# A branch prefetch hint at the head of each engine's loops in a mixture-of-experts and attention kernel

### Which function is being tuned?

```python
x = x + 0.5 * ffn(layernorm(x))      # 8 experts, each token goes to the one its gate picks
x = x + attn(layernorm(x))           # causal, 16 heads of 8 channels, with a LoRA term in both projections
x = x + 0.5 * ffn(layernorm(x))      # the same experts again

# ffn: logits = (x @ wg_red.T) @ unit(wg).T ; e = argmax(softmax(logits)) ; score = max(softmax(logits))
#      out = score * (gelu(x @ w1[e] + b1[e]) @ w2[e] + b2[e])       # 128 -> 512 -> 128
# attn: softmax(q @ k.T / sqrt(8), causal) @ v, then the output projection
```

### What was edited?

Each of the three helpers that write a loop now gives the loop the engine that it runs on and `hint_back_edge=True`.

```diff
 def tile_steps(eng, step):                 # experts: VectorE, ScalarE, TensorE
-            with eng.Fori(FIRST // RING, LAST // RING) as turn:
+            with nc.Fori(FIRST // RING, LAST // RING, engines=[eng.engine], hint_back_edge=True) as turn:
                 for r in range(RING):
                     step(turn * RING + r, r, turn)
...
 def quads(eng, quad):                      # attention: GpSimd, SyncE
-            with eng.Fori(0, B - 1) as b:
+            with nc.Fori(0, B - 1, engines=[eng.engine], hint_back_edge=True) as b:
                 for r in range(QUADS):
                     quad(b, r, b * QUADS + r)
...
 def score_steps(eng, step, head, tail):    # attention: VectorE, ScalarE, TensorE
-            with eng.Fori(0, B - 1) as b:
+            with nc.Fori(0, B - 1, engines=[eng.engine], hint_back_edge=True) as b:
                 for g in range(head, head + BATCH_STEPS):
                     at(b, g)
```

### What does the profiler show before the change?

One profiled execution on the slowest core, in us unless ns is written; L12 is line 12 of the kernel. 1 busy time (PEld: TensorE's weight loads), 2 busy tenths in 40 slices (PEclk: granted clock), 3 DMA queues, 4 the chain that ended last, 5 costly groups with the idle time before them and its releaser, 6 DMA issues.

```text
span 888.8 us, 22476 instructions
## 1 busy us (share of the span) xinstructions
PE 704.4 (79%) x7424; PEld 418.0 (47%) x7425; DVE 580.8 (65%) x1376; ACT 451.8 (51%) x814; POOL 346.8 (39%) x559
## 2 busy tenths in 40 slices
PE   1838888837375999998999899999998865578786
PEld 1727777625121344433344333344433465477775
DVE  5473333375278799996999889999993094533332
ACT  1204444314251777776777577877778721144343
POOL 5025777523262223332223322223333230266675
PEclk9999999958575899997999989999999985599999
DMA  9681222131875011110111110111100032212220
GB/s 285 118 214 54 64 65 62 33 90 54 276 267 192 3 45 45 46 47 4 44 45 46 47 38 12 43 45 45 46 4 4 1 96 67 56 53 65 63 71 14
DMA packets 65628, 63.82 MB, mean 72 GB/s; under 512 B 9122, under 2 KB 53019, under 8 KB 65532
## 3 DMA queue, kind: packets, MB, share of 16 engines
q1 hardware_dynamic: 59292, 49.80, 19.9%
q0 software_dynamic: 6240, 12.74, 5.1%
HBM read 36.47 MB, written 28.71 MB: 73 GB/s over the span
## 4 chain that ended last, share of the span: by engine, by line
PE 38%; DVE 25%; issue 17%; POOL 10%; DMA 7%; ACT 2%; SPq 1%; POOLq 0%; DVEq 0%; ACTq 0%
DVE mxb L650 14%; PE ps L819 9%; PE ps L776 6%; PE ps L800 4%; DMA xin<-rows_d,token 3%; PE ps L770 3%; POOL out_dram L1037 3%; PE ps L1359 3%; POOL x_d L1037 3%; PE ps L1321 2%; POOL xin L1029 2%; PE ps L1369 2%; DVE stats L1100 2%; PE ps L904 2%; PE ps L743 2%
## 5 line engine op out<-in xcount | busy, mean ns | idle before, releaser
L650 DVE TENSOR_REDUCE mxb<-ps 128x4 f32<-128x512 f32 x576 | 358.2, 684 | 57.8 <-PE ps L776 55.7
L581 ACT ACTIVATE arena<-ps 128x1024 f32<-128x1024 f32 (+3 forms) x384 | 297.5, 816 | 107.4 <-PE ps L800 103.3
L819 PE MATMUL ps<-arena 128*32 128x256 f32 (+3 forms) x3072 | 184.6, 339 | 3.6 <-POOL arena L545 1.9
L1288 ACT ACTIVATE arena<-ps,arena 128x128 f32<-128x128 f32 x312 | 89.2, 369 | 171.3 <-PE ps L1359 171.3
L545 POOL TENSOR_SCALAR_AFFINE_SELECT arena<-arena 128x256 f32<-128x256 f32 x256 | 101.6, 405 | 142.5 <-ACT arena L581 139.7
L800 PE MATMUL ps<-arena 59*128 59x512 bf16 (+3 forms) x768 | 124.0, 337 | 14.9 <-issue 7.5
L776 PE MATMUL ps<-arena 56*128 56x128 bf16 (+2 forms) x1280 | 117.9, 273 | 19.6 <-DVE mxb L650 15.2
L1029 POOL DMA_INDIRECT xin<-rows_d,token x78 | 80.6, 1033 | 91.5 <-DVE token L1211 68.3
L819 PEld LDWEIGHTS ps<-arena 128*32 128x32 f32 x3072 | 67.2, 109 | 81.2 <-issue 57.4
L776 PEld LDWEIGHTS ps<-arena 56*128 56x128 bf16 x1280 | 50.4, 97 | 101.1 <-DVE mxb L650 76.4
L1359 PE MATMUL ps<-arena 128*128 128x128 f32 x624 | 91.8, 293 | 0.0
(11 more groups left out here) (162 smaller groups left out, 647.3 us busy)
## 6 DMA issues: line engine op xcount, KB each, us to landing
arena<-stack_d SPq DMA_DIRECT2D x64, 224.0 KB
stack_d<-arena SPq DMA_DIRECT2D x32, 384.0 KB, 3.6
rows_d<-z_sb SPq DMA_DIRECT2D x8, 528.0 KB, 7.1
x_sb<-in_L_attn_x_dram SPq DMA_DIRECT2D x4, 512.0 KB, 6.3
w_sb<-in_L_ffn_w_dram SPq DMA_DIRECT2D x1, 2048.0 KB, 9.3
rows_d<-in_L_attn_x_dram SPq DMA_DIRECT2D x1, 2048.0 KB, 14.0
arena<-ones_f SPq DMA_DIRECT2D x1, 2048.0 KB
x_sb<-x_d SPq DMA_DIRECT2D x4, 512.0 KB, 6.1
```

The lines of the kernel that those rows point to most:

```text
L581: act.activation(prob[:, t % PRING, g, :, 0:n], ps[:, 2 * g:2 * g + 2, 0:n], ACT.Exp, scale=SCALE).then_inc(exp_done[g], 1)
L650: v.tensor_reduce(outs, ins, AX_X, ALU.max).then_inc(ring_free, 1)
L819: mm = pe.matmul(ps[32 * h:32 * h + 32, PV_BANK, CW - n + lo:CW - n + hi], v_aug[:, r, j, h, :], prob[:, t % PRING, h // 2, h % 2, lo:hi], ...
L1288: gelu = act.activation(hT[:, (r - 1) % 2, k, :], ps[:, 2 + (r - 1) % 2, k * P:(k + 1) * P], ACT.Gelu, bias=w1_now[:, (r - 1) % 2, F + k:F ...
```

### How long did it take before?

| what | value |
|---|---|
| median of three runs | 886.38 us (881.63 to 887.53) |
| the profiled execution: time, span | 890.5 us, 888.8 us |
| TensorE matmul busy | 704.4 us, 79% |
| VectorE busy | 580.8 us, 65% |
| ScalarE busy | 451.8 us, 51% |
| GpSimd busy | 346.8 us, 39% |
| chain that ended last, by engine | TensorE 38%, VectorE 25%, issue 17%, GpSimd 10%, DMA 7% |
| mean granted TensorE clock | 0.908 |

### What was predicted before the run?

Attention was taken as bound by VectorE's row maxima alternating with TensorE's matmuls, the expert stages by GpSimd's gathers and scatters. From 886.4 us, hiding both fetches (12.9 us) gives 873.5 us; taking off 11 us, it predicted 875.5 us, range 870 to 888.

### Faster or slower?

New time over old: 1.0058, so slower.

The kernel with the hints is slower. Medians of 17 runs each: 889.45 us (881.33 to 893.95) with them, 884.97 us (880.05 to 888.81) without; the ratio is 1.0058, 95% interval 1.0036 to 1.0079, which is 5.1 us of 884.97 us (3.2 to 7.0 us); the two medians by themselves are 4.5 us apart. One of the twelve runs of experiment 1 took 1228.73 us, and its ratio is taken without it.

A forecast was written before the change was run, and what follows sets the result against it.

The forecast's parts named there:

- the forecast of 1% faster: Whole kernel: 875.5 us predicted with the hints; faster by over 1% was given a chance of 0.55.
- the two gaps in attention, 3.8 and 3.7 us: TensorE's attention loop over batches: gaps of 3.78 and 3.69 us are the fetch of the loop's first instructions after taken branches.
- each return to the loop's head (an edge) costs more than its gap, 7.0 and 5.9 us: Attention: the two quads about each edge take 7.0 and 5.9 us over two plain quads, as the pipeline must refill.
- a lower granted clock in just the two slices of the edges: Attention: the profile page shows a lower granted clock in just the two slices of the edges; no separate size given.
- the hint would hide both fetches: Attention's two taken branches: hiding both fetches saves 12.9 us, to 873.5 us; 11 us taken off as part may stay.
- the forecast's way to a slower kernel: Attention: hint spent long before the branch, both gaps stay and the exit gets its own: 886.4 + 6.5 = 893 us.
- all of the edges' 12.9 us belonged to TensorE's branch, the other engines' being hidden: Attention's edges: other engines' branches come back together with TensorE's work, hidden beside it, so 12.9 us go with TensorE's fetches.
- the expert loops had nothing to win: Two expert stages: paced by GpSimd's gathers and scatters, no gap repeating at every sixth tile, so the hints win nothing.
- leaving a hinted loop might cost: Attention's exit, third iteration: a hint saying "taken" may fetch the wrong way, giving about 6.5 us back, to 880 us.

The follow-up runs named there:

- experiment 1: Hint on TensorE alone and in the two expert loops alone, against the kernel before without hints: 885.38 us, ratio 1.0010 (0.9972 to 1.0047).

### Why the forecast of 1% faster was wrong, and what made the kernel slower

**That the two gaps in attention, 3.8 and 3.7 us, are the fetch behind a taken branch: right.** TensorE's closing branch takes 0.08 us when it falls through and 3.8 to 3.9 us when taken, with a fetch of a 16 KB block about 1.0 us into it. The page "Runtime: NRT & Kernel Launch" of the Trainium skill says, under "Instruction fetch mechanics", that a taken branch whose target is outside the window held by the engine must wait for that page to be fetched; this trace agrees, with 3.8 us for the branch.

**That each return to the loop's head (an edge) costs more than its gap, 7.0 and 5.9 us: right, and the clock is part of it.** The forecast read a lower granted clock in just the two slices of the edges; the page has lower slices at the start of attention too, up to about 311 us, but none other in the rest of the loop. Behind the first gap the granted clock averaged 0.54 from 402 to 412 us, near the lower of its two levels (1.2 GHz), after 3.8 us in which TensorE stood. In the kernel with a hint five steps ahead of the branch it was 0.59 from 400 to 404 us and 1.00 from there to 412 us, and the quad of heads at this edge took 30.3 us instead of 32.3 us, with a gap only 0.3 us shorter.

**That the hint would hide both fetches: this is the step that failed.** The forecast priced the two hidden fetches at 12.9 us and took 11 us of them off, on the hint's name alone. With the hint at the loop's head TensorE's taken branches still took 3.44 us each; with it 341 instructions ahead of the branch instead of 3,052, 3.4 and 3.7 us; with it 146 ahead, 3.4 and 3.7 us. With no hint on TensorE they took 4.0 and 3.3 us where only the code was shifted by an instruction, and 3.4 and 3.3 us where the other engines had hints. The fetch began about 1.0 us into the branch, with the hint at the loop's head as without it. So both gaps stayed, as the forecast's way to a slower kernel had it, but not because the hint was spent too long before the branch. On VectorE the same hint took the wait behind the branch from 2.9 to 0.2 us. In the second and third iteration of the hinted loop VectorE and the other small engines fetched nothing, and TensorE fetched 13 blocks in each. That the difference is made by a body too large to stay is what these two facts suggest; a short body with a long jump, or a cut-down TensorE body, was not tried.

**That all of the edges' 12.9 us belonged to TensorE's branch, the other engines' being hidden: wrong.** They were hidden only as long as TensorE's was there. With TensorE's loop written out and no hint at all, an edge quad took 28.8 and 28.9 us against 25.4 us, so 3.4 us of each edge stayed, behind a gap of 2.0 us in front of VectorE's reductions. TensorE's share was about 6 us, of which 3.8 us are left over the whole of attention (386.9 us instead of 390.7 us), as most of the other quads got longer. Even that kernel took 883.70 us, ratio 1.0002 (0.9969 to 1.0034). One execution says little here: from attention's last quad to the end of the span the traced kernels differ by up to 5 us (176.9 to 181.7 us) with no order by their hints. Why nothing of the 3.8 us came through in the medians is open, beyond the 2.7 us that the interval allows.

**That the expert loops had nothing to win: right for the branches, and what the hint did there was not foreseen.** TensorE's taken branch there takes 0.2 us, so nothing could be won on it. With the hint, TensorE fetched no block from about 96 us to the loop's exit at 161.95 us, and one 2.5 us behind the exit (1.3 to 2.5 us in the four exits with this hint); without it, that block had come at 109.5 us. The late fetch can meet the gather that is issued just behind the exit. In four exits with TensorE's hint this gather landed 4.12, 2.91, 2.18 and 4.02 us after its issue; in fourteen without it, in 2.2 us but for one of 3.2 us. The steps of the last four tiles took 11.4, 8.7, 8.8 and 11.6 us, against 8.5 us (first stage) and 9.0 us (second) on average without. That is 10.1 - 8.8 = 1.3 us for each exit. But the early fetch costs as well: in six of those fourteen stages it met a gather inside the loop, which then took 3.2 to 4.8 us. Both together, from VectorE's step for the 11th tile to that for the last, the two kernels with TensorE's hint took 73.24 and 76.43 us on average in the two stages, the seven without it 72.13 and 76.59 us: 149.7 - 148.7 = 1.0 us in all, less than single kernels differ by. Timed alone, this hint gave 1.0010 (0.9972 to 1.0047), which is 0.9 us and can't be told from nothing.

**That leaving a hinted loop might cost: the direction was right, place and size were not.** The forecast put a gap of about 6.5 us directly at TensorE's exit from attention. There is none there. A smaller one came later and on GpSimd: in the last batch, GpSimd stood idle for 3.5 to 3.8 us, most of it with its input ready, in all three kernels with hints on the four smaller programs in attention, and in none of the other six. Most of it was hidden beside a load that TensorE waited for at the same time: from the 14th to the 15th quad those three took 25.2, 26.5 and 25.8 us, the others 24.4 to 24.8 us, so 25.8 - 24.6 = 1.2 us were lost.

**The main cause of the 5.1 us, then:** the hints on the four smaller programs in attention, VectorE's, ScalarE's, GpSimd's and SyncE's. With attention's hints alone the ratio was 1.0033 (1.0006 to 1.0059), and with TensorE's left out of them 1.0039 (1.0010 to 1.0067), about 3 us. That it is what the hint says and not the added instruction is shown too: the same number of other instructions at the heads of the same loops gave 1.0005 (0.9978 to 1.0032), all hints 1.0058 (1.0036 to 1.0079). How they cost it is shown only in part. GpSimd's gap in the last batch, with a block fetched in the middle of it, fits this. But it stands 75 us behind GpSimd's exit from the loop, and why its code is still late there is open. The traces place 1.2 us in attention and 1.0 us in the expert stages, 2.2 of the 5.1 us. The other 2.9 us were not found. GpSimd's hint was not tried by itself.

### What carries over to other kernels?

A prefetch hint on a loop's closing branch acts on the returns to the loop's head and on the exit, so count both: a branch whose record is 0.2 us, taken three times, has nothing to pay for the exit with. And where a delay shows up in a new place, look whether an old one went away elsewhere: the late block cost 1.3 us at each exit here, and the two stages as a whole only 1.0 us. Look up in the queues of the trace whether the engine fetches inside the loop: where it streams many blocks in each iteration, check that the hint shortens the branch's record before its saving is put in a sum. And where several engines have a stall at the same point, the longest hides the others: taking it away brings the next one to light.

### What did the runs show of the hardware?

- The records of the sequencer tell a branch's price: TensorE's compare-and-branch took 0.08 us falling through, 0.2 us taken in the expert loops, and 3.3 to 4.0 us in attention, with a fetch of 16 KB inside the branch.
- A hint can keep fetches from being made: in the hinted attention loop the engines other than TensorE made no instruction fetch at all in 260 us (345 to 605 us), where there had been 13.
- An instruction block in flight can hold up a gather: with a block of 16 KB, 0.9 to 1.6 us long in the expert stages, beside it, the gather issued behind the loop's exit landed in up to 4.1 us instead of 2.2 us. Of the 25 gathers later than 80 us into the span that took over 3.1 us in the nine traces (the median of all is 2.8 us), 24 had an instruction block in flight.
- What a hint costs can fall far from its loop: GpSimd left its loop at about 609 us and stood idle from 682.4 to 685.9 us, its input ready from about 683.3 us on, with an instruction fetch at 684.3 us.
